# One exponential over two neighbouring banks, with a ring claimed and freed in pairs

**Trace summary.** The page is one execution under the profiler, slowest core; times in us unless marked ns, Lnnn a source line. Parts: engine busy times, 40 slices in busy tenths (PEclk is TensorE's granted clock), DMA queues, the critical chain, the costliest instruction groups (busy, mean ns, idle before and its releaser), DMA issues. The chain is left out here.

```text
span 1114.8 us, 19633 instructions
## 1 busy us (share of the span) xinstructions
PE 1009.0 (91%) x7032; PEld 392.7 (35%) x7032; DVE 868.9 (78%) x1855; ACT 741.3 (66%) x1415; POOL 297.7 (27%) x281
## 2 busy tenths in 40 slices
PE   4799999999999999999999999999996986679870
PEld 1123333233333323233333333333223664468660
DVE  3798898989889898988989898898915489973126
ACT  2057888788788887878887787887785542124335
POOL 4102213030321303032130303110001115768655
PEclk9999999999999999999999999999998999899895
DMA  4814352533435253443535344251003900033246
GB/s 128 223 49 140 85 150 74 128 117 76 139 77 152 75 132 102 92 139 70 153 76 138 106 87 139 62 148 28 11 2 95 291 1 1 1 107 61 26 111 207
DMA packets 100141, 111.41 MB, mean 100 GB/s; under 512 B 14160, under 2 KB 84048, under 8 KB 100048
## 3 DMA queue, kind: packets, MB, share of 16 engines
q1 hardware_dynamic: 95056, 103.37, 34.7%
q0 software_dynamic: 4992, 6.82, 3.2%
HBM read 57.53 MB, written 51.84 MB: 98 GB/s over the span
## 5 line engine op out<-in xcount | busy, mean ns | idle before, releaser
L637 DVE TENSOR_REDUCE neg_max<-max_ps 128x1 f32<-128x512 f32 x1024 | 656.8, 679 | 103.0 <-PE max_ps L395 100.5
L521 ACT ACTIVATE probs<-ring_ps 128x512 f32<-128x512 f32 x1024 | 545.6, 600 | 140.1 <-PE ring_ps L413 139.9
L395 PE MATMUL max_ps<-k_main,q_main 64*128 64x512 bf16 x1024 | 387.7, 393 | 13.3 <-DMA k_tail<-qk_rows 6.8
L413 PE MATMUL ring_ps<-q_tail,k_tail 64*128 64x512 bf16 x1024 | 316.2, 378 | 0.7 <-DMA q_tail<-max_part 0.7
L403 PE MATMUL ring_ps<-q_main,k_main 64*128 64x512 bf16 x1024 | 311.7, 382 | 1.5 <-ACT probs L521 0.6
L424 PE MATMUL pv_ps<-probs,v_ones 128*32 128x512 f32 x2048 | 272.7, 605 | 0.8 <-ACT probs L521 0.8
L403 PEld LDWEIGHTS ring_ps<-q_main,k_main 64*128 64x128 bf16 x1024 | 67.1, 94 | 274.0 <-ACT probs L521 231.3
L289 POOL CAST part<-whole 128x512 bf16<-128x512 f32 x28 | 17.0, 608 | 548.9 <-ACT whole L537 548.9
L395 PEld LDWEIGHTS max_ps<-k_main,q_main 64*128 64x128 bf16 x1024 | 95.8, 94 | 125.5 <-DVE neg_max L637 71.1
L413 PEld LDWEIGHTS ring_ps<-q_tail,k_tail 64*128 64x128 bf16 x1024 | 95.4, 95 | 10.8 <-DMA q_tail<-max_part 1.2
L1208 ACT ACTIVATE hidden<-h_ps,fb_sb 128x512 f32<-128x512 f32 x64 | 43.7, 688 | 46.3 <-PE h_ps L1054 46.2
(11 more groups left out here) (168 smaller groups left out, 910.5 us busy)
## 6 DMA issues: line engine op xcount, KB each, us to landing
qk_rows<-part SPq DMA_DIRECT2D x96, 384.0 KB, 3.9
q_main<-qk_rows SPq DMA_DIRECT2D x64, 256.0 KB
k_main<-qk_rows SPq DMA_DIRECT2D x64, 256.0 KB
x_stage<-in_L_attn_x POOLq DMA_DIRECT2D x16, 256.0 KB, 4.4
z<-in_L_attn_x SPq DMA_DIRECT2D x16, 256.0 KB, 5.2
x_rows<-z SPq DMA_DIRECT2D x16, 256.0 KB, 2.6
sum_rows<-z SPq DMA_DIRECT2D x16, 256.0 KB, 2.9
z<-sum_rows SPq DMA_DIRECT2D x16, 256.0 KB, 5.5
```

The source lines that it names most:

```text
L395: nc.tensor.matmul(max_ps[:, n % BANKS, :], q_main[c][rows, pair, t * P:(t + 1) * P], k_main[c][rows, pair, :], start=True, stop=True).the ...
L413: nc.tensor.matmul(exp_bank(n), k_tail[c][rows_of(j % 2), 2 * g + j // 2, t * P:(t + 1) * P], q_tail[c][rows_of(j % 2), 2 * g + j // 2, :] ...
L521: nc.scalar.activation(probs[u % 2][:, j, :], exp_bank(n), ACT.Exp, scale=SCALE).then_inc(exp_done, 1)
L637: nc.vector.tensor_reduce(neg_max[pair // HP][:, parity_of(slot), pair % HP, t:t + 1], max_ps[:, n % BANKS, :], AX.X, ALU.max, negate=True ...
```

**Timings so far.**

| | us |
|---|---|
| median of 3 runs | 1117.4 |
| the profiled execution | 1116.6 |
| its span | 1114.8 |
| TensorE (PE) busy | 1009.0 (91%) |
| VectorE (DVE) busy | 868.9 (78%), of it 656.8 in the 1024 maxima, mean 679 ns |
| ScalarE (ACT) busy | 741.3 (66%), of it 545.6 in the 1024 exponentials, mean 600 ns |
| four exponentials back to back in a unit without a side task | 2.06 |
| units without a side task, 453.17 to 455.67 by the start of their exponentials | 2.50 |
| PE, DVE and ACT busy in 453 to 458 (no side tasks) | 4.97 DVE, 5.00 PE, 4.40 ACT of 5.00 |
| the same in 475 to 483 (side tasks q, proj, k) | 5.73 DVE, 8.00 PE, 6.10 ACT of 8.00 |
| batch to batch, by the first layer norm statistics (441.48 and 490.48) | 49.0 |

**Computes.**

```python
qkv = einsum('bse,ef->bsf', x, w_qkv)            # -> q, k, v of 16 heads
scores = einsum('bhsd,bhtd->bhst', q, k) * 8 ** -0.5
attn = softmax(scores, axis=-1)
out = einsum('bhst,bhtd->bhsd', attn, v)
x = layernorm(x + out.reshape(b, s, e) @ w_out)
```

**Modification.** The exponentials of heads 0 and 1, and of heads 2 and 3, become one ScalarE instruction of 128 x 1024 over two neighbouring banks. It waits for the scores of both heads, and a single event frees both banks. A side task, which uses one bank, takes two places of the ring, so that the pairs stay aligned: the ring has 88 places for a batch instead of 76.

```diff
-        task = [("misc", u)] if u in TASK else []
+        task = [("misc", u), ("unused", u)] if u in TASK else []
...
+    def exp_banks(n):
+        first = exp_place[n] % RING_BANKS
+        return ring_ps[:, first:first + 2, :]
+
...
-            if kind == "exp" or has(TASK[i], of):
+            if kind == "exp" or kind == "misc" and has(TASK[i], of):
...
-                pe.wait_ge(exp_done, TILES_B * of + i + 1)
+                pe.wait_ge(exp_done, TILES_B // 2 * of + i // 2 + 1)
...
-            pe.wait_ge(exp_done, TILES_B * b + GROUP * u + GROUP)
+            pe.wait_ge(exp_done, (TILES_B * b + GROUP * u + GROUP) // 2)
...
-            for j in heads:
-                n = GROUP * u + j
-                act.wait_ge(scores_b, TILES_B * b + n + 1)
-                nc.scalar.activation(probs[u % 2][:, j, :], exp_bank(n), ACT.Exp,
-                                     scale=SCALE).then_inc(exp_done, 1)
+            n = GROUP * u + heads[0]
+            act.wait_ge(scores_b, TILES_B * b + n + 2)
+            nc.scalar.activation(probs[u % 2][:, heads[0]:heads[0] + 2, :], exp_banks(n), ACT.Exp,
+                                 scale=SCALE).then_inc(exp_done, 1)
```

**After the run.** New time over old: 1.0807, so slower.

The kernel became slower: 1206.79 us, the median of 4 runs (1205.37 to 1207.02), against 1116.72 before in as many runs (1114.75 to 1117.55). The ratio is 1.0807, with a 95% interval of 1.0788 to 1.0825, so some 90 us were added. The profiled execution's span grew from 1114.8 to 1205.2 us.

What follows compares the result with a forecast made beforehand. Units without a side task were taken as bound by VectorE's four maxima (2.50 us), those with one by TensorE's order of work. Sum: 1117 + 64 + 11 + 15 - 5, about 1202 us, range 1175 to 1225.

Steps and rivals of the forecast that it cites:

- ScalarE's saving is small and that ScalarE doesn't bind: ScalarE's fixed cost for each second exponential goes: a pair takes about 1.06 us against 1.09; ScalarE doesn't bind anyway.
- chunk 1 can't start before 2.04 us after chunk 0: In units with a side task, chunk 1 waits for chunk 0's whole exponential: 0.92 + 1.06 + 0.06 = 2.04 us.
- Units with a short task: xT, norm and outT, 92 in all: chunk 1 now starts after 1.35 us; each loses 0.7 us, 64 us.
- With a long one: q, k, v and proj, 58 in all: chunk 1 now starts after 1.85 us; each loses 0.2 us, 11 us.
- The transposes of the maxima: 31 side tasks that must wait for chunk 0's pair as well: some 0.5 us each, 15 us.
- VectorE's catching up: VectorE catches up on backlogs in the new waits, which may return 5 us.
- units without a task keep 2.50 us: Units without a side task stay at 2.50 us, as their pair is free just in time.
- The way to no loss that the prediction named: Two-bank exponential ends under 0.4 us, tasks cover it, fewer events help ScalarE: about 1113 us; faster 0.03, within 0.3% 0.02.

**Why the prediction was right.**

The prediction said 1202 us, range 1175 to 1225; measured were 1206.8. The mechanism that it named is the one that the traces show. One term was sized too high and one left out, and these two errors partly cancelled.

**The main cause.** The kernel lost 90 us because TensorE stood waiting for the exponential of the chunk that it had just computed. A unit computes the scores of four heads in two chunks of two, with a side task between them in most units. Two pairs of banks are a ring of depth two: the task takes one, chunk 1 needs the other at once. Units with such a task account for 75.0 of the 90.2 us, units that only keep the task's places in the ring for 8.7, and those in which the transposes of the maxima claim chunk 0's pair for another 8.7; units without a task returned 2.2. With the full change chunk 1 starts 2.03 us after chunk 0, where it started after 1.34 (short tasks) or 1.8 (long ones), in batch after batch. With the padding alone the kernel took 1145.3 us, with the late start and joint release of the exponentials alone 1183.4, and with both but no wide instruction 1218.1, against 1116.7 before. With the whole change kept, and only the side tasks moved behind the product with V, it took 1138.7.

**That ScalarE's saving is small and that ScalarE doesn't bind: right.** The prediction put the pair's exponential at 1.06 us from the slope between a copy of 512 and a cast of 128 elements (0.91 ns an element). It takes 1.02, against 1.08 to 1.09 for two of 512. The Trainium skill, page "ScalarE: Activation LUTs", section "What ACT_TABLE_LOAD costs", gives an ACTIVATE with immediate scale and bias as 186 ns and 0.833 ns an element. Estimated by that page, 512 elements take 613 ns and 1024 take 1039 ns; this case's traces have 600 and 1023, and agree to about 2%. The shorter instruction did bring something, but only because the change had made it the thing waited for: with two exponentials of 512 in its place, and waits and banks still in pairs, the kernel took 1218.1 us, 11.3 more than the 1206.8 of the change.

**That chunk 1 can't start before 2.04 us after chunk 0: right, with two small errors that cancel.** The exponential began 0.95 us after chunk 0 rather than 0.92, and took 1.02 rather than 1.06. With the 0.06 from its end to chunk 1's start, which was an estimate and which the trace shows, that makes the 2.03 measured.

**The terms of the sum.** Units with a short task (four transposes): 64 us forecast, 62.7 measured. With a long one (projections): 11 and 12.3. The transposes of the maxima: 15 forecast and 8.7 measured, the one term that was badly sized. One kind lost the half microsecond as said (2.73 to 3.24 us), but the other went only from 3.23 to 3.24. The prediction took all units with a task as bound by TensorE's own order, and this one wasn't: before the change TensorE waited in it for VectorE, which was behind with the statistics of the layer norm (in one such unit before, a matmul for the maxima at 494.22 us comes after 0.32 us of idle time, ended by a reduction). VectorE catches up in the waits that the change makes in earlier units. With the padding alone, which doesn't hold this unit, the same unit fell to 2.95 us, which fits. VectorE's catching up was put down as 5 us; in the units without a task it returned 2.2, and the rest of it is in the maxima's term. The two together were forecast as 10 us and came to 6.5.

**What was missed: the units whose task is left out.** The prediction counted only tasks that run. Eleven units of the first and the last two batches keep their places in the ring without a task, and went from 2.88 to 3.78 us in the loop's usual pace: 8.7 us in all. The terms that were forecast came to 81.5 us instead of 85, so the units left out of the count more than made up the difference. That the whole is off by only 5 us, and not by the 8.7 of these units, is luck.

**That units without a task keep 2.50 us: right.** They are 2.50 us before and after, bound by VectorE's four reductions (VectorE was busy 4.97 of 5.00 us in such units before). There the pair of chunk 0 is claimed again only in the next unit, behind chunk 1 and the product with V, and is free in time.

**The way to no loss that the prediction named** (a two-bank exponential of under 0.4 us, so that the tasks cover it) has no support: it takes 1.02 us.

**What to carry to other kernels.**

A ring's depth counts in the units in which it is claimed. Four banks freed one by one are four steps of slack, in pairs they are two, and a side user that takes a whole pair leaves one. Before joining two instructions of an engine that isn't the bottleneck, look for the next claim of what they read, and count the work of the claimant that stands between: here 1.34 to 1.84 us from the start of one chunk to the start of the next, against the 2.03 after which its pair was free. The Trainium skill bears on this in the page "Perfetto Trace Analysis", section "Optimizing Scalar/DVE Operations": grouping can help where the engine is saturated, and where it isn't but makes bubbles on others, splitting instructions may help. This case agrees in part. Joining on a ScalarE that was 66% busy cost 8%, but splitting the instruction alone, with waits and banks still in pairs, made it 1218.1 us, 11.3 us slower still. What had to stay apart was the waiting and the release. Where the joint form is wanted all the same, put other work of the claimant between the chunk and the next use of its pair: moving the side tasks gave back 68 of the 90 us, and left the kernel 22 us slower than before the change.

**What the runs showed that was not expected.**

A place that is skipped in a static ring can cost as much as one that is used. After the change a unit whose task was left out took 3.78 us, as one with the task, with 1.21 us in which TensorE had nothing to do. With the padding alone both took 3.37 us (short tasks), and with the waits and releases in pairs alone both 3.62. Before the change the skipped place cost part of it: 2.88 us, against 2.50 without a task in the plan and 3.09 with a short one.

The share of busy time says little of the cause: TensorE at 84% and VectorE at 73% after look like an ordinary mix. The idle time of TensorE for an exponential, 65.6 us against 0.6, names the wait, and the whole loss, unit by unit, came out only from the starts of the same matmul in successive chunks.
